# Taking the unread filler matmuls out of two instruction orders of a four-layer block

### What is the reference?

```python
x = x + tanh(g_xattn[0]) * L0_xattn(layernorm(x), ctx, ctx, mask, ...)   # 16 heads
x = x + tanh(g_ffn[0])   * L0_ffn(layernorm(x), W, b, Wg, bg)            # 8 experts, gated
x = x + tanh(g_xattn[1]) * L1_xattn(layernorm(x), ctx, ctx, ...)         # two key sets, 16 heads, layer norms
x = x + tanh(g_ffn[1])   * L1_ffn(layernorm(x), w_red, wg, w1, b1, w2, b2)   # best of 8 experts
x = x + tanh(g_xattn[2]) * L2_xattn(layernorm(x), ctx, 32, ...)          # softmax over the 32 best keys
x = x + tanh(g_ffn[2])   * L2_ffn(layernorm(x), tile_sigs, W, b)         # expert by position
x = x + tanh(g_xattn[3]) * L3_xattn(ctx, ctx, layernorm(x), W_out, b_out)
x = x + tanh(g_ffn[3])   * L3_ffn(layernorm(x), Ws, bs, Wg, Wu, Wd)      # 2 best of 8 experts
```

### Which lines change?

All words of step `C` are left out of both lists: 52 matmuls in phase A and 25 in phase C. Apart from that, ORDER_C now begins `V02 V03 V12 V13` where it began `V02 V12 V03 V13`. The lines that differ, cut to the places with fillers:

```diff
 ORDER_A = words(
...
-    "Q12 C50 J00 J10 S21 Q03 S31 G00 S02 G10 S12 C10 G20 A01 ...
-    "... E31 B01 J12 C50 S03 S13 ...
-    "... V10 E02 C00 C20 J03 B21 ...
-    "... X01 X11 C10 Z20 C80 E13 ...
-    "B03 U22 Y01 B13 L30 V12 B23 C20 X02 ...
-    "... Y03 Y13 Z12 C80 Z31 Y23 L01 L11 Z22 Z03 Z13 R20 Z32 L02 C40 L12 Z23 L21 K0 L31 "
-    "C20 C20 Z33 L22 L03 K1 L32 ...
+    "Q12 J00 J10 S21 Q03 S31 G00 S02 G10 S12 G20 A01 ...
+    "... E31 B01 J12 S03 S13 ...
+    "... V10 E02 J03 B21 ...
+    "... X01 X11 Z20 E13 ...
+    "B03 U22 Y01 B13 L30 V12 B23 X02 ...
+    "... Y03 Y13 Z12 Z31 Y23 L01 L11 Z22 Z03 Z13 R20 Z32 L02 L12 Z23 L21 K0 L31 "
+    "Z33 L22 L03 K1 L32 ...
 ORDER_C = words(
-    "V02 V12 V03 V13 F0 D00 ...
-    "F1 G0 C00 M01 E00 C80 D13 M02 E10 E20 E30 M11 ... S10 E01 C20 O12 ...
-    "... L02 L12 J03 T2 C30 C10 J13 R2 L03 L13 C50 T3 R3 ")
+    "V02 V03 V12 V13 F0 D00 ...
+    "F1 G0 M01 E00 D13 M02 E10 E20 E30 M11 ... S10 E01 O12 ...
+    "... L02 L12 J03 T2 J13 R2 L03 L13 T3 R3 ")
```

### What did one profiled run look like?

One profiled execution on the slowest core, in us unless ns is written; L12 is line 12 of the kernel. 1 busy time (PEld: TensorE's weight loads), 2 busy tenths in 40 slices (PEclk: granted clock), 3 DMA queues, 4 the chain that ended last, 5 costly groups with the idle time before them and its releaser, 6 DMA issues.

```text
span 814.9 us, 12433 instructions
## 1 busy us (share of the span) xinstructions
PE 656.1 (81%) x3772; PEld 437.7 (54%) x3772; DVE 574.0 (70%) x1805; ACT 292.6 (36%) x673; POOL 216.2 (27%) x224
## 2 busy tenths in 40 slices
PE   4799979899978999867599565899898985499991
PEld 2455545464343443335499333666775552499991
DVE  2928696968799687896455579379878686377773
ACT  3241313135415466532276343224241341144330
POOL 4112010123031050023245610112212337134441
PEclk9899989999989999988599656899999985599996
DMA  9999999000000000000111200000005001111216
GB/s 264 291 202 181 199 212 132 0 1 1 1 1 0 27 15 0 1 1 17 50 53 58 69 0 0 1 1 2 1 1 216 27 18 46 44 52 52 58 55 167
DMA packets 68152, 51.24 MB, mean 63 GB/s; under 512 B 4992, under 2 KB 65468, under 8 KB 67849
## 3 DMA queue, kind: packets, MB, share of 16 engines
q1 hardware_dynamic: 61002, 41.78, 24.8%
q0 software_dynamic: 3520, 7.27, 2.7%
q10 hardware_dynamic: 3583, 1.62, 0.8%
HBM read 21.05 MB, written 29.61 MB: 62 GB/s over the span
## 4 chain that ended last, share of the span: by engine, by line
PE 46%; DVE 33%; issue 6%; POOL 4%; DMA 4%; ACT 3%; DVEq 2%; SPq 1%; ACTq 1%; POOLq 0%
PE pa L1981 6%; PE pa L1059 6%; PE pa L536 5%; PE pa L519 4%; DVE x L704 4%; PE py L551 4%; DVE shifted L744 3%; DVE g L742 3%; PE td L494 3%; PE py L1994 3%; POOL rows L918 3%; PE td L586 3%; DVE bn_st L640 2%; PE py L1070 2%; DVE K L1684 2%
## 5 line engine op out<-in xcount | busy, mean ns | idle before, releaser
L903 POOL TENSOR_TENSOR rstd_x<-var,mhalf 128x4 f32<-128x4 f32 x32 | 33.1, 1035 | 289.3 <-DVE var L647 289.2
L1817 POOL DMA_INDIRECT outputs<-qT,dest x62 | 62.8, 1013 | 98.0 <-DVE dest L1907 83.7
L1981 PE MATMUL pa<-xnT,shifted 128*128 128x128 f32 x652 | 84.7, 286 | 1.5 <-ACT xnT L1941 1.5
L1981 PEld LDWEIGHTS pa<-xnT,shifted 128*128 128x128 f32 x652 | 80.9, 202 | 2.3 <-DVE shifted L1862 2.3
L1059 PE MATMUL pa<-qT,K 128*128 128x512 f32 (+1 forms) x160 | 73.9, 601 | 3.9 <-ACT prob L1196 2.6
L860 ACT ACTIVATE xn_rows<-x,shift_x,rstd_x 128x128 f32<-128x128 f32 x128 | 52.6, 484 | 56.9 <-POOL shift_x L905 56.9
L1196 ACT ACTIVATE prob<-pa,nmax 128x512 f32<-128x512 f32 (+1 forms) x80 | 54.2, 684 | 40.1 <-DVE nmax L1416 39.5
L877 ACT ACTIVATE prob<-pa 128x512 f32<-128x512 f32 (+1 forms) x96 | 50.2, 600 | 50.3 <-PE pa L536 50.3
L742 DVE TENSOR_REDUCE g<-pa 128x8 f32<-128x616 f32 x64 | 50.9, 795 | 16.5 <-PE pa L519 15.7
L1416 DVE TENSOR_REDUCE nmax<-pa 128x1 f32<-128x512 f32 (+1 forms) x80 | 52.3, 686 | 7.0 <-PE pa L1059 6.6
L1994 PE MATMUL py<-shifted,prob 128*128 128x128 f32 x404 | 54.8, 279 | 2.8 <-DVE prob L1896 2.2
(11 more groups left out here) (240 smaller groups left out, 1211.8 us busy)
## 6 DMA issues: line engine op xcount, KB each, us to landing
rows<-no_row SPq DMA_DIRECT2D x2, 10400.0 KB, 95.0
big<-in_big SPq DMA_DIRECT2D x1, 4288.0 KB, 12.9
big<-in_big SPq DMA_DIRECT2D x1, 4112.0 KB, 14.8
qT<-rows SPq DMA_DIRECT2D x60, 65.0 KB, 1.9
prob<-outputs SPq DMA_DIRECT2D x8, 256.0 KB, 3.8
x<-in_x SPq DMA_DIRECT2D x4, 256.0 KB, 8.3
W<-in_W SPq DMA_DIRECT2D x2, 512.0 KB, 3.6
prob<-outputs ACTq DMA_DIRECT2D x4, 256.0 KB, 6.6
```

The source lines that it names most:

```text
L1817: pool.indirect_dma_start(w.outputs[:, :], bass.IndirectOffsetOnAxis(ap=w.dest[:, place, j:j + 1], axis=0), w.tile_y[:, place, j, :], None ...
L1981: mm = pe.matmul(w.pa[:, bank, i * P:(i + 1) * P], first[:, j, (half * nc + i) * P:(half * nc + i + 1) * P], w.tile_rowsT[:, j * P:(j + 1) ...
```

### What were the times without the change?

| what | before |
|---|---|
| median of 3 runs | 816.35 us (812.11 to 817.69) |
| profiled execution | 816.71 us, span 814.9 us |
| mean granted TensorE clock | 0.883 |
| TensorE busy | 656.1 us, 81% |
| VectorE busy | 574.0 us, 70% |
| ScalarE busy | 292.6 us, 36% |
| GpSimd busy | 216.2 us, 27% |
| filler matmuls (line L607) | 77, 24.5 us |
| chain that ended last | TensorE 46%, VectorE 33% |

### What happened to the run time?

New time over old: 1.0065, so slower.

Without the fillers the kernel takes 820.07 us (median of 20 runs, 814.77 to 822.87), with them 813.17 us (median of 20 runs, 810.39 to 817.69). The medians lie 6.9 us apart. The ratio of the runs is 1.0065, with a 95% interval of 1.0047 to 1.0083: 0.65% slower, about 5.3 us, small but clear of noise.

The account below looks back on a forecast made before the run. Where the change acts, a chain between TensorE and VectorE was taken to bound the kernel, neither full. Minus 4 to 5 us, plus 5 to 12, gave about 4 us slower: 820 us, range 808 to 832 us.

Parts of the forecast that it names:

- The way to the other side: Whole kernel: surrounding work alone raises the clock, most of the 8.75 us gained, about 808 us; faster by over 1%: 0.13.
- The gain: Four longest filler pieces in the chain of waits, 8.75 us as upper bound: about half gained, 4 to 5 us.
- The cost of the expert matmuls: Phase C, 505 to 510 us and after: one or two matmul groups at half clock cost 2 to 4 us.
- The cost at 360 to 380 us: Stretch at 360 to 380 us: without fillers its real matmuls may stay at 1.2 GHz, costing 2 to 4 us.
- Another 1 to 4 us at places such as 250 us: Places such as 250 us, where the clock may fall without fillers: 1 to 4 us lost.
- The swapped words of the second list: Second list: the swap of two bias words moves well under a microsecond.

### Why was the prediction right in its time and wrong in its terms?

**The main cause.** Taking all fillers out made the kernel 0.65% slower (820.07 against 813.17 us) because in two stretches where TensorE holds up the rest its matmuls fell from 2.4 to 1.2 GHz (granted clock 0.50 instead of 0.87 from 350 to 380 us, and 0.50 instead of 1.00 from 510 to 520 us). The end of phase A from 353 us to GpSimd's first scatter took 27.4 us instead of 22.9, and the first expert matmuls of phase C, with nothing beside them, 15.7 us instead of 10.2. With the 30 fillers of these two places put back and the other 47 left out, the ratio to the kernel before went from 1.0065 to 0.9965; with either place alone put back it was 0.9993 and 0.9996.

**The time.** 820 us was forecast and 820.07 measured, and part of that is luck. The forecast was 4 us on top of 816.35 us, the median of the three runs of the kernel before that were known; twenty runs put that kernel at 813.17 us, and the change at 5.3 us by the ratio. And the sum hit by terms that miss in both directions. The way to the other side that was named, that the surrounding work alone holds the clock up, did not come: without fillers the clock was 0.50 in both stretches.

**The gain, forecast at 4 to 5 us, about half of the 8.75 us of fillers in the chain: too large in the trace, and mostly not located.** The longest pieces in the chain hid no saving. The kernel before without its 20 fillers at the end of phase A still has the 32 ahead of them; it and the changed kernel ran with nearly the same clock up to 345 us, and VectorE's instructions at 342 us started within 0.02 us of each other. Where the piece of 2.48 us at 250 us is gone, TensorE came 2.3 us sooner to its next matmul and then waited for VectorE. The pieces of 2.13 and 1.40 us at 362 and 368 us pay for themselves by the clock. Only the fillers at the end of phase C (the piece of 2.74 us) gave something: against the kernel before, GpSimd's next group of scatters came forward by 1.2 us. Only 0.55 us of that reached the last scatters, which wait for positions from VectorE and follow one another every 1.26 us. By time it is worth 0.35% or 2.9 us (0.1 to 0.6%) to leave out the 47 fillers other than the 30; where all but that half microsecond lies was not shown.

**The cost of the expert matmuls, forecast at 2 to 4 us for one or two groups at half clock: right in kind, too small.** Three groups of 16 took 3.5 to 3.8 us instead of 2.05, 5.5 us in all. Between the two profiled executions 3.5 us of it are not seen, because the kernel before had a fall of the clock right behind (0.66 from 520 to 535 us). Two other kernels have the same words in phase C: with only the later 11 fillers at the end of phase A out the same fall was there (0.66), with all 20 of that place out it was not (1.00), and against the latter the whole 5.5 us stay. Whether the fillers make that fall likelier was not shown.

**The cost at 360 to 380 us, forecast at 2 to 4 us: right in kind, too small.** It was 4.5 us at the first scatter and 3.9 us at the loop behind it, and that is net: the two filler pieces of 3.5 us in the chain there are gone. The forecast counted their removal as a gain of its own; if that gain is counted in full, the slower clock cost 8.0 us up to the scatter (27.4 against 22.9 less 3.5). The later fillers of the place (C40 behind L02 and the two C20 behind L31) carry it: with only these 11 matmuls out the stretch took 27.0 us. C80 ahead of them held the clock at 1.00 up to 355 us, through a stretch in which VectorE is busy 4.8 of 5 us, and carried 0.4 us.

**Another 1 to 4 us at places such as 250 us: not seen there.** The clock stayed at 1.0 from 245 to 345 us without fillers. A fall at 625 us cost 1.6 us in the execution after. The two other profiled executions without the 10 fillers of phase C had one of the same cost at 565 us instead; of the five with them, one had such a fall at 538 us and two the longer one at 522 us, so it can't be put down to the change.

**The swapped words of the second list: right.** From 449 to 456 us, across them, the shift of VectorE's instructions against the kernel before went from 0.40 to 0.42 us.

**What stays open.** The two places don't add up exactly. Put back into the changed kernel together, the 30 fillers are worth 1.0%; those of either place alone 0.7%, with intervals of 0.35% to each side. The 20 at the end of phase A, taken out of the kernel before alone, gave a ratio of 1.0019 (0.9992 to 1.0047), and the 10 of phase C, taken out alone, six runs between 807.79 and 822.77 us. How the cost is split between them is known from the traces, 4 to 4.5 and 5.5 us, and not from the times.

### What carries over to other kernels?

A filler matmul is worth its place just ahead of TensorE work that holds up the rest of the kernel. Where TensorE waits for another engine anyway, its own length is not what it costs (2.5 us of fillers at 250 us, nothing gained without them). So price it by what the matmuls behind it take at either clock (here 2.05 against 3.8 us per group), and not by its own length. That a filler stands in the chain of waits doesn't make its time a saving; look at what the next matmul waits for once the filler is gone (here VectorE's L704). Remove fillers place by place: by time 47 of the 77, taken together, were a cost here (0.35%), and 30 a gain (1.0%).

### What did the runs show of the hardware that was not expected?

The clock falls at different places in runs of the same instructions. Ahead of the end of phase A the kernel before and the variant with only that place's 20 fillers out have the same program, and from 40 to 50 us the granted clock was 0.77 in the one and 0.95 in the other; from 520 to 535 us, again with the same words, 0.66 and 1.00. One such fall moved everything behind it by 1.6 to 3.5 us. So two single executions of one kernel can differ by as much as the change is worth (the twenty runs of the kernel before lie between 810.39 and 817.69 us), and a pair of traces tells a cost only stretch by stretch. The Trainium skill, "TensorE: Matmul & The Clock Gate", Part 1, says that the point at which the clock rises varies between runs of one kernel. The pair above shows no difference of that kind: from 41.5 to 44 us the clock is back at 1.00 in both. It is a further fall that differs: from 45 to 48 us the clock is 0.50 in the kernel before and 1.00 in the variant.
